# Local attention's scores as three products of high and low parts of q and k

### What is the reference?

```python
def _layer(x, wqkv, qs, ksc, wo, lg, lb, w1, b1, w2, b2):
    h = shift_token(x)
    q, k, v = jnp.split(h @ wqkv, 3, axis=-1)          # 8 heads of 64
    q = l2norm(to_heads(q)) * qs
    k = l2norm(to_heads(k)) * ksc
    q, k = rotary_xpos(q, k)
    o = local_attention(q, k, to_heads(v))
    x = x + o @ wo
    ...

def local_attention(q, k, v):                          # windows of 256
    ...
    sim = jnp.einsum('bhwid,bhwjd->bhwij', bq * QK_SCALE, bk)
    mask = (i < j) | (i > j + WINDOW) | (j == -1)
    sim = jnp.where(mask, -jnp.finfo(sim.dtype).max, sim)
    attn = jax.nn.softmax(sim, axis=-1)
    out = jnp.einsum('bhwij,bhwjd->bhwid', attn, bv)
    ...
```

### What does the change do?

The transposed q and k are kept as a high and a low part (float32r), the low one made by a subtraction on VectorE. The scores of two heads, one on rows 0 to 63 and one on rows 64 to 127, are issued together as three products each, alternating between the heads. The first product waits until both heads' earlier scores have been read. `raw`, `square`, `rot_cos` and `rot_sin` now lie over the stage; the raw weights of v and o go to a new buffer `early`, over which `score`, `prob` and `probT` lie; and the waits follow from that.

```diff
--- before.py
+++ after.py
@@ -726,7 +726,10 @@
         cleared_after_block(nc, ctx, semaphores)
 
 
-        w_raw = shared["stage"][:, :].rearrange("p (m k n) -> p m k n", m=2, k=K)
+        early = sb("early", [P, 12 * KEYS])
+        w_raw = [shared["stage"][:, m * K * D:(m + 1) * K * D].rearrange("p (k n) -> p k n", k=K) for m in range(2)]
+        w_raw += [early[:, m * K * D:(m + 1) * K * D].rearrange("p (k n) -> p k n", k=K) for m in range(2)]
+        score, prob, probT = (early[:, a * 4 * KEYS:(a + 1) * 4 * KEYS].rearrange("p (i n) -> p i n", i=4) for a in range(3))
         w_hi, w_lo = sb("w_hi", [P, 4, K, D], F32R), sb("w_lo", [P, 4, K, D], F32R)
         next_normal, rows_prev = shared["normal"], shared["rows_prev"]
         stats, moments, rstd = sb("stats", [P, J, 2, 6]), sb("moments", [P, J, 2]), sb("rstd", [P, J])
@@ -736,21 +739,21 @@
         z = [shared["rows"], sb("z", [P, J, D])]
 
         hT_hi, hT_lo = sb("hT_hi", [P, K, S + 1], F32R), sb("hT_lo", [P, K, S + 1], F32R)
-        raw, square = sb("raw", [P, 2, D]), sb("square", [P, 2, D])
-        rot_cos, rot_sin = sb("rot_cos", [P, 2, D]), sb("rot_sin", [P, 2, D])
+        raw, square, rot_cos, rot_sin = (shared["stage"][:, a * 2 * D:(a + 1) * 2 * D].rearrange("p (m d) -> p m d", m=2)
+                                         for a in range(4))
         sumsq, rnorm = sb("sumsq", [P, 2, 2 * HEADS]), sb("rnorm", [P, J, 2 * HEADS])
         turned = shared["normal"][:, :, :].rearrange("p (j m) d -> p j m d", j=2)
-        qT, kT = sb("qT", [P, K, S]), sb("kT", [P, K, S])
+        qT_hi, qT_lo = sb("qT_hi", [P, K, S], F32R), sb("qT_lo", [P, K, S], F32R)
+        kT_hi, kT_lo = sb("kT_hi", [P, K, S], F32R), sb("kT_lo", [P, K, S], F32R)
         v = sb("v", [P, J, D])
-        score = sb("score", [P, 4, KEYS])
         low = sb("low", [P, 4])
-        prob, probT = sb("prob", [P, 4, KEYS]), sb("probT", [P, 4, KEYS])
         total, reciprocal, inverse = sb("total", [P, 2, HEADS]), sb("reciprocal", [P, 2, HEADS]), sb("inverse", [P, D])
         inverseT, oT = sb("inverseT", [P, D]), sb("oT", [P, D])
         oT_hi, oT_lo = sb("oT_hi", [P, 2, K, P], F32R), sb("oT_lo", [P, 2, K, P], F32R)
         gen, s_bank, t_bank, o_bank = ([ps(f"{x}{i}") for i in range(2)] for x in ("gen", "s_bank", "t_bank", "o_bank"))
 
         w_in, w_hi_done, w_lo_done = [sem("w_in0"), sem("w_in1")], sem("w_hi_done"), sem("w_lo_done")
+        turned_hi_done = sem("turned_hi_done")
         small_in, tab_done, mask_done, edge_zero = sem("small_in"), sem("tab_done"), sem("mask_done"), sem("edge_zero")
         z_in, stored = [sem("z_in0"), sem("z_in1")], [sem("stored0"), sem("stored1")]
         gen_done, gen_free = sem("gen_done"), [sem("gen_free0"), sem("gen_free1")]
@@ -799,10 +802,8 @@
                   .then_inc(z_in[p], 16)
 
             def weights(m):
-                if m >= 2:
-                    sp.wait_ge(w_lo_done, m - 1)
                 src = wqkv[layer, :, m * D:(m + 1) * D] if m < 3 else wo[layer, :, :]
-                sp.dma_start(w_raw[:, m % 2, :, :], src.rearrange("(k p) n -> p k n", p=P)).then_inc(w_in[m % 2], 16)
+                sp.dma_start(w_raw[m], src.rearrange("(k p) n -> p k n", p=P)).then_inc(w_in[m % 2], 16)
 
             sp.sem_inc(z_in[0], 16)
             for m in range(2):
@@ -822,7 +823,7 @@
                 sp.wait_ge(stored[0], 16 * J * NS // 2)
                 rows_of_first_sequence(sp, shared, y_dram, rows_ahead)
                 shifted_rows(sp, shared, y_dram, 0, rows_ahead)
-                sp.wait_ge(w_lo_done, 4)
+                sp.wait_ge(k_scaled, NS * J)
                 for c in range(2):
                     mlp_weights(sp, shared, w1, w2, layer, c, P, weights_ahead)
 
@@ -844,7 +845,7 @@
 
         @block.gpsimd
         def _(pool):
-            pool.tensor_scalar(w_hi[:, 0, :, :], w_raw[:, 0, :, :], 1.0, 0.0, ALU.mult, ALU.add).then_inc(w_q_hi_done, 1)
+            pool.tensor_scalar(w_hi[:, 0, :, :], w_raw[0], 1.0, 0.0, ALU.mult, ALU.add).then_inc(w_q_hi_done, 1)
             pool.memset(rows_prev[0:1, 0, :], 0.0).then_inc(edge_zero, 1)
             pool.memset(hT_hi[:, :, 0:1].bitcast(FP32), 0.0).then_inc(edge_zero, 1)
             pool.memset(hT_lo[:, :, 0:1].bitcast(FP32), 0.0).then_inc(edge_zero, 1)
@@ -894,6 +895,7 @@
 
             pool.sem_inc(turn_done, 2)
             pool.wait_ge(tab_done, 4)
+            pool.wait_ge(w_lo_done, 2)
             for j in range(2):
                 turn(0, j, None)
 
@@ -953,17 +955,22 @@
                 mm.then_inc(gen_done, 1)
 
             def scores(n, i):
-                q, h = i // HEADS, i % HEADS
-                if h == 0:
+                q, m = i // HEADS, i % HEADS // 2
+                if m == 0:
                     if q == 0:
                         wait_read_before(pe, n, "Tk0")
                     else:
                         wait_read(pe, n, f"Tk{q}")
-                pe.wait_ge(low_done, n * ITEMS + (i + 1))
-                rows = slice(DH * (h % 2), DH * (h % 2) + DH)
+                pe.wait_ge(low_done, n * ITEMS + (i + 2))
                 N = keys_of[q]
-                pe.matmul(s_bank[i % 2][:, 0:N], qT[rows, h // 2, q * P:(q + 1) * P],
-                          kT[rows, h // 2, (q + 1) * P - N:(q + 1) * P], start=True, stop=True).then_inc(s_done, 1)
+                terms = [(qT_hi, kT_hi), (qT_hi, kT_lo), (qT_lo, kT_hi)]
+                for a, (q_part, k_part) in enumerate(terms):
+                    for e in range(2):
+                        rows = slice(DH * e, DH * e + DH)
+                        mm = pe.matmul(s_bank[e][:, 0:N], q_part[rows, m, q * P:(q + 1) * P],
+                                       k_part[rows, m, (q + 1) * P - N:(q + 1) * P], start=(a == 0), stop=(a == 2))
+                        if a == 2:
+                            mm.then_inc(s_done, 1)
 
             def transposed_probs(n, i):
                 pe.wait_ge(prob_done, n * ITEMS + (i + 5))
@@ -996,7 +1003,6 @@
                 for t in range(LAST_STEP + 1):
                     if t < ITEMS and t % 2 == 0:
                         scores(n, t)
-                        scores(n, t + 1)
                     if LAG_PV < t <= ITEMS + LAG_PV and t % 2 == 0:
                         weighted_values(n, t - LAG_PV - 1)
                     if LAG_T <= t < ITEMS + LAG_T:
@@ -1032,8 +1038,8 @@
                 elif kind == "v":
                     act.activation(v[:, j, :], src[:, :], ACT.Copy).then_inc(gen_free[g % 2], 1)
                 elif kind in ("Tq", "Tk"):
-                    dst = qT if kind == "Tq" else kT
-                    act.activation(dst[:, :, tile], by_group, ACT.Copy).then_inc(gen_free[g % 2], 1)
+                    dst = qT_hi if kind == "Tq" else kT_hi
+                    act.activation(dst[:, :, tile], by_group, ACT.Copy).then_inc(turned_hi_done, 1)
                 elif kind == "Ti":
                     act.wait_ge(oT_done, n * J + (j + 2))
                     act.activation(inverseT[:, :], src[:, :], ACT.Copy).then_inc(gen_free[g % 2], 1)
@@ -1074,7 +1080,7 @@
 
             def high_part(m):
                 act.wait_ge(w_in[m % 2], 16 * (m // 2 + 1))
-                act.activation(w_hi[:, m, :, :], w_raw[:, m % 2, :, :], ACT.Copy).then_inc(w_hi_done, 1)
+                act.activation(w_hi[:, m, :, :], w_raw[m], ACT.Copy).then_inc(w_hi_done, 1)
 
             for g, label in enumerate(AHEAD_OF_LOOP):
                 if label == "q0":
@@ -1095,6 +1101,12 @@
                     dve.wait_ge(hT_hi_done, n * K + (j + 1))
                     dve.tensor_tensor(hT_lo[:, j, 1:S + 1], src[:, :], hT_hi[:, j, 1:S + 1].bitcast(FP32), ALU.subtract)\
                        .then_inc(gen_free[g % 2], 1)
+                elif kind in ("Tq", "Tk"):
+                    tile = slice(j * P, (j + 1) * P)
+                    hi, lo = (qT_hi, qT_lo) if kind == "Tq" else (kT_hi, kT_lo)
+                    dve.wait_ge(turned_hi_done, n * (2 * J) + (2 * j + (1 if kind == "Tq" else 2)))
+                    dve.tensor_tensor(lo[:, :, tile], src[:, :].rearrange("p (k t) -> p k t", k=K),
+                                      hi[:, :, tile].bitcast(FP32), ALU.subtract).then_inc(gen_free[g % 2], 1)
                 elif kind == "o":
                     dve.tensor_tensor(z[p][:, j, :], src[:, :], z[p][:, j, :], ALU.add).then_inc(gen_free[g % 2], 1)
 
@@ -1201,13 +1213,14 @@
                     dve.wait_ge(w_hi_done, m)
                 else:
                     dve.wait_ge(w_q_hi_done, 1)
-                dve.tensor_tensor(w_lo[:, m, :, :], w_raw[:, m % 2, :, :], w_hi[:, m, :, :].bitcast(FP32), ALU.subtract)\
+                dve.tensor_tensor(w_lo[:, m, :, :], w_raw[m], w_hi[:, m, :, :].bitcast(FP32), ALU.subtract)\
                    .then_inc(w_lo_done, 1)
 
             for g, label in enumerate(AHEAD_OF_LOOP):
                 if label == "q0":
                     low_part(0)
                     low_part(1)
```

(2 more changed lines are left out.)

### What did one profiled run look like?

The page is one execution under the profiler, slowest core; times in us unless marked ns, Lnnn a source line. Parts: engine busy times, 40 slices in busy tenths (PEclk is TensorE's granted clock), DMA queues, the critical chain, the costliest instruction groups (busy, mean ns, idle before and its releaser), DMA issues. The chain is left out here.

```text
span 3507.9 us, 54143 instructions
## 1 busy us (share of the span) xinstructions
PE 3376.0 (96%) x18464; PEld 2571.9 (73%) x18464; DVE 1654.8 (47%) x3634; ACT 1260.4 (36%) x3138; POOL 907.2 (26%) x787
## 2 busy tenths in 40 slices
PE   7999988999999989999999999999999999999998
PEld 5777766777777667777777767777776777777776
DVE  4565656556555643333333265555555433333332
ACT  4455455555555411111111155555554111111111
POOL 2121115444444360000000054444443600000000
PEclk9999999999999999999999999999999999999999
DMA  2111121000000130000000010000001311111100
GB/s 87 59 54 46 69 82 50 25 26 25 26 25 28 55 100 30 31 30 31 30 30 32 29 47 25 26 25 29 25 25 55 99 31 31 30 31 30 30 13 13
DMA packets 106004, 137.57 MB, mean 39 GB/s; under 512 B 21994, under 2 KB 50650, under 8 KB 105708
## 3 DMA queue, kind: packets, MB, share of 16 engines
q1 hardware_dynamic: 101100, 125.29, 11.0%
q0 software_dynamic: 4608, 8.39, 1.7%
HBM read 83.33 MB, written 50.33 MB: 38 GB/s over the span
## 5 line engine op out<-in xcount | busy, mean ns | idle before, releaser
L19 PE MATMUL up_mlp<-hT_hi_mlp,w_hi_mlp 128*128 128x512 f32 (+1 forms) x1408 | 564.2, 401 | 21.4 <-DVE hT_lo_mlp L1515 17.3
L20 PE MATMUL up_mlp<-hT_lo_mlp,w_hi_mlp 128*128 128x512 f32 (+1 forms) x1408 | 561.6, 399 | 0.0
L21 PE MATMUL up_mlp<-hT_hi_mlp,w_lo_mlp 128*128 128x512 f32 (+1 forms) x1408 | 560.9, 398 | 0.0
L1523 DVE SCALAR_TENSOR_TENSOR u_mlp<-up_mlp,b_col_mlp,gelu_mlp 128x512 f32<-128x512 f32 (+1 forms) x176 | 132.2, 751 | 882.0 <-ACT gelu_mlp L1466 882.0
L1466 ACT ACTIVATE gelu_mlp<-up_mlp,b_col_mlp 128x512 f32<-128x512 f32 (+1 forms) x176 | 121.0, 687 | 1023.5 <-PE up_mlp L21 1023.4
L1053 ACT ACTIVATE prob_att<-score_att,low_att 128x384 f32<-128x384 f32 (+2 forms) x512 | 273.6, 534 | 242.9 <-DVE low_att L1122 180.0
L1122 DVE CUSTOM_DVE_ANT_0 score_att<-s_bank_att,mask_att,rnorm_att 128x384 f32<-128x384 f32 (+2 forms) x512 | 247.5, 514 | 232.9 <-PE s_bank_att L965 170.7
L19 PEld LDWEIGHTS up_mlp<-hT_hi_mlp,w_hi_mlp 128*128 128x128 f32 (+1 forms) x1408 | 262.7, 187 | 97.7 <-DVE hT_lo_mlp L1515 20.4
L19 PE MATMUL gen_att<-w_hi_att,hT_hi_att 128*128 128x512 f32 x768 | 320.5, 417 | 9.5 <-issue 8.7
L21 PEld LDWEIGHTS up_mlp<-hT_hi_mlp,w_lo_mlp 128*128 128x128 f32 (+1 forms) x1408 | 262.9, 187 | 70.0
L20 PEld LDWEIGHTS up_mlp<-hT_lo_mlp,w_hi_mlp 128*128 128x128 f32 (+1 forms) x1408 | 263.0, 187 | 67.4
(11 more groups left out here) (170 smaller groups left out, 5976.1 us busy)
## 6 DMA issues: line engine op xcount, KB each, us to landing
stage_shared<-in_L_ffn_w_dram SPq DMA_DIRECT2D x60, 256.0 KB, 4.1
x_cross<-in_x_dram SPq DMA_DIRECT2D x8, 1024.0 KB, 5.9
out_dram<-x_cross SPq DMA_DIRECT2D x32, 256.0 KB, 2.1
z<-z_cross SPq DMA_DIRECT2D x32, 256.0 KB, 2.1
rows_shared<-z SPq DMA_DIRECT2D x8, 1024.0 KB, 5.6
z_att<-z SPq DMA_DIRECT2D x8, 1024.0 KB
y<-rows_shared SPq DMA_DIRECT2D x32, 256.0 KB, 2.0
y<-z_att SPq DMA_DIRECT2D x32, 256.0 KB, 2.1
```

Source lines behind the costliest of these rows:

```text
L19: pe.matmul(out, lhs_hi, rhs_hi, start=first, stop=False)
L20: pe.matmul(out, lhs_hi, rhs_lo, start=False, stop=False)
L21: return pe.matmul(out, lhs_lo, rhs_hi, start=False, stop=last)
L1523: dve.scalar_tensor_tensor(out=u[0:r, :], in0=bank[pair_of(p, place(c, last))][0:r, :], scalar=b1_col[0:r, 0, c:c + 1], in1=gelu[0:r, :], ...
```

### How fast was the old version?

| | us |
|---|---|
| Time, median of 3 runs | 3509.37 (3504.64 to 3514.73) |
| Profiled execution, its own time | 3509.56 |
| Its span | 3507.9 |
| PE busy | 3376.0 (96%) |
| PE weight loads busy | 2571.9 (73%) |
| DVE busy | 1654.8 (47%) |
| ACT busy | 1260.4 (36%) |
| POOL busy | 907.2 (26%) |

### Faster or slower?

Run time went up by 2.2%.

The changed kernel takes 3581.85 us (3578.21 to 3588.0) against 3507.35 us of the kernel before measured with it: slower by 2.15%, ratio 1.0215 with a 95% interval of [1.0203, 1.0228]. The forecast was 3492 us, with a range of 3474 to 3514. The profiled execution took 3588.0 us, its span is 3586.3 us.

A forecast was written before the change was run, and what follows sets the result against it. The prediction took TensorE to bound local attention. Scores saving 20 us and weights about 2 us, less 5 us of new TensorE waits, gave 17 us saved and 3492 us, range 3474 to 3514.

The forecast's parts named there:

- TensorE sets the pace: In local attention, TensorE busy 198.57 of 200 us: score savings count nearly whole, work added to VectorE is mostly hidden.
- Two heads' products run side by side: Scores: 0.14 us saved a pair for 384 keys, 0.08 for 256, 0.05 lost for 128; 20 us in all.
- The strongest way to a slower time: Scores: six products one behind the other, 1.06 instead of 0.84 us a pair, 3551 us; any slower result had chance 0.11.
- The subtractions on VectorE and the longer hold of the banks: Local attention: 128 subtractions of about 0.69 us, each holding a gen bank longer, charged as 5 us of new TensorE waits.
- Weights no longer wait for a stage buffer: At a layer's start: weights are free of the wait for a stage buffer, about 2 us won.

### Why the forecast of 3492 us was wrong

**The main cause.** The change made TensorE wait for a PSUM bank, the buffer that its projections and transposes write. Before, ScalarE's copy released the bank of a transposed q tile; now a subtraction on VectorE does, and it stands in VectorE's list behind a split, the sums and sines and the spreading of the reciprocals. At the end of a sequence, where TensorE goes on to the next sequence's first v projection, the bank comes 2.94 us late, in 14 of 16 passes: 41 us of idle time. Behind 13 of these 14 waits TensorE's granted clock falls to 0.50, the 1.2 GHz level, and its products come 0.43 us apart instead of 0.24; over the execution the mean clock fell from 0.985 to 0.977, which is 82.5 us of clock missing against 52.6, so 30 us more. (In the other three executions the mean clock was 0.979 to 0.980, so the usual cost of the clock is somewhat smaller.) Taking the two subtractions first at that one place, with the same work, brought the time from 3581.85 to 3529.83 us: 52 of the 74.5 us. In the profiles 32.5 us of idle time and 25.2 us of TensorE's busy time went with it. Putting a wait of 2.85 us there in the kernel before, and nothing else, brought that one from 3507.41 to 3567.33 us. The order of VectorE's list and TensorE's need could be read from the trace of before: the v projection started at 632.18 us, and VectorE reached the end of the work that stands ahead of such a subtraction only at 634.69 us.

**Step by step.**

- *TensorE sets the pace, so what the scores save counts nearly whole.* Right as a reading of before, where it was busy for 198.57 of 200 us. But it was taken to mean that work added elsewhere is hidden.
- *Two heads' products run side by side, so that their six products take 0.70 us a pair of 384 keys instead of 0.84, in all 20 us saved.* Right, and somewhat better than forecast. Over all 16 passes the mean from a pair's first product to the next work fell from 0.904 to 0.722 us (384 keys) and from 0.641 to 0.549 us (256), and rose from 0.441 to 0.483 us (128). That is 16 x (8 x 0.182 + 4 x 0.092 - 4 x 0.042) = 26 us. The 0.84 us is what most pairs of before take, but some took up to 1.38 us, and the 0.53 us assumed for 128 keys is more than their mean. The Trainium skill, page "TensorE: Matmul & The Clock Gate", section "The mechanism", says that tiles of the array in different row groups overlap in time. The trace agrees: for 384 columns the third products of both heads start 0.17 us behind the second ones, no more than one product of that width would need alone by the 0.24 us of 512 columns.
- *The strongest way to a slower time: the six products run one behind the other, 3551 us.* It did not happen. The slower side came from a step that was given no way of its own.
- *The subtractions on VectorE and the longer hold of the banks cost 5 us of TensorE waits.* This is the step that failed. VectorE had room by its share (118.24 of 200 us), but the question was when it reaches the subtraction. TensorE's idle time grew by 72.4 us: 41 us for the bank of the v projection, 24 us more for the lows, the bounds that VectorE takes of each row of scores before their bank is free (27.4 against 3.3 us), and 7 us elsewhere. Moving one more subtraction behind the two lows that it held up took a further 11 to 13 us (3529.83 to 3516.44 us, and from 22 to 11 us above the kernel before as measured with each).
- *The clock was not in the sum at all.* It added 30 us by the profile's mean clock. The Trainium skill, the same page, section "HAM oscillation — how this bites in real kernels", describes a wait for DMA that comes back with each tile and makes the engine start the next tile at the lower clock. The trace agrees in kind, for a wait on another engine: 0.50 was granted behind a 2.94 us wait that returns in each sequence.
- *Weights no longer wait for a stage buffer, 2 us won.* Nothing was won or lost: with the new buffers and waits but the old scores the kernel took 3509.79 us, ratio 1.0007 [0.9997, 1.0017].

The profiled spans add up so: 72.4 us of idle time and 30 us of clock, less 26 us of scores saved, make 76 of the 78.4 us by which the span grew.

**What the idea was worth.** With the subtractions left out (the low parts zero, all six products issued) the kernel took 3494.28 us, 13 us under before. So even free low parts would have given about half of the 26 us. The profile of that kernel has TensorE busy for 26.9 us less than before but idle for 11.6 us longer, 9 us of it in waits for the lows. With the subtractions in and the three named ones moved it was 3516.44 us, still 0.29% over before. Against the scores' gain stand, in its profile, 9.7 us of waits for the reciprocals' spreading, which the first move itself brought in, and 9 us more than before for the lows. Whether an order without either would get below the kernel before was not tried. Nor was it measured by itself what the scores' wait for both heads' lows costs against one wait for each head.

### What carries over to other kernels?

When a second engine joins the release of a buffer, ask at which point of its instruction list it will reach that work, not how busy it is: here 0.69 us of work on an engine that was busy for 61% of the stretch (122.86 of 200 us) came so late that TensorE waited 2.94 us for the bank. The trace of the kernel before shows that point, since its list was the same but for the new work. Look for the buffer's next writer at each place where it is used, above all where the engine that sets the pace goes straight on to it. And where TensorE is the engine that waits, price the waits and the clock behind them together: 40 us of repeated waits alone cost 60 us.

### What did the runs show of the hardware?

The changed kernel, and the kernel before with the wait put in and its float32 scores, had 14 waits each of 2.85 to 2.97 us on TensorE at the same place, and 25 of these 28 were followed by half clock. Waits of 1.0 us, once a sequence, were not: in the kernel with the two subtractions taken first the granted clock stands at 1.00 from 580 to 1240 us, while eight such waits lie in that stretch, and four of 1.15 to 1.50 us besides.

The copy that spreads the reciprocals, 128x512 in float32 on VectorE, took 1.42 us in the list ahead of the late bank and 0.43 us at 677.86 us of the same execution. What makes it longer was not tested.
